# Layer 0 scan: B rows in f32, y's clip on ScalarE, and side work on GpSimd

## What was changed

The bf16 parts, the selection and the steps that build them are gone; a matmul with one column of the f32 identity, spread over 128 columns, takes the row of B from the f32 rows. y's lower bound is a ReLU on ScalarE that reads PSUM, and the upper one is part of the product with z. The last product with C is done by VectorE in two chunks, and the last y in four pieces. GpSimd bounds z and multiplies the second sequence's dt by u. TensorE adds a unit's product one unit later, and there are four slots for these products.

```diff
         wog = sb("wog", [P, B, ET, D], ctx=ctx)
-        bc3 = sb("bc3", [3 * 2 * DS, NTOK], BF16, ctx=ctx)
         bcr = xn[:].rearrange("p t d -> p (t d)")[32:64, :]
-        sel = sb("sel", [3 * 2 * DS, DS, P], BF16, ctx=ctx)
-        DA_SLOTS, H_SLOTS, G_SLOTS = 3, 3, 2
+        DA_SLOTS, H_SLOTS, G_SLOTS = 3, 3, 4
         dA = sb("dA", [P, DA_SLOTS, S], ctx=ctx)
...
         taps = dA[:, 0, 0:KC * P].rearrange("p (k n) -> p k n", k=KC)
-        twice = gs[:].rearrange("p s n -> p (s n)")
+        twice = gs[:, 0:2, :].rearrange("p s n -> p (s n)")
         free = xp[:].rearrange("p e b n -> p (e b n)")
...
         xdbl_mm, xdbl_out, dt_mm, dt_out = sem("xdbl_mm"), sem("xdbl_out"), sem("dt_mm"), sem("dt_out")
-        bc_out, softp, rows_step = sem("bc_out"), sem("softp"), sem("rows_step")
+        bc_out, softp, y_clip = sem("bc_out"), sem("softp"), sem("y_clip")
         bc_saved, brow, brow_in, crow = sem("bc_saved"), sem("brow"), sem("brow_in"), [sem("crow0"), sem("crow1")]
...
         y_step, y_mm = sem("y_step"), sem("y_mm")
-        TAPS, SKIP, SEL, NEGA = KC, KC + ET, KC + ET + 1, KC + ET + 2
-        ROWS, YSTEP = 5, 2 * ET
+        TAPS, SKIP, NEGA = KC, KC + ET, KC + ET + 1
...
         EXP_AT, LN_AT = {0: CPB, 1: CPB + 1}, 4
-        PART_AT, REST_AT = {3: 0, 7: 1, 11: 2}, {6: 1, 10: 2}
-        BOUND_AT = {15 + 2 * i: i for i in range(B * ET)}
+        LAST = NU - 1
+        def pieces(b):
+            if b < B - 1:
+                return [(e, slice(b * S, (b + 1) * S),
+                         ps[:, 4 + e * CPB:4 + (e + 1) * CPB, :].rearrange("p a n -> p (a n)")) for e in range(ET)]
+            return [(e, chunk(b * CPB + hf), ps[:, 4 + e * CPB + hf, :]) for e in range(ET) for hf in range(CPB)]
...
                 if b > 0:
-                    pe.wait_ge(y_step, YSTEP * (b - 1) + ET)
+                    pe.wait_ge(y_clip, ET)
                 pe.matmul(ps[:, 4 + e * CPB + hf, :], skip[:, e, :], u[:, e, t0:t0 + CH], start=True, stop=False)
             def b_row(q):
                 b, n, e = units[q]
-                pe.wait_ge(l0_const, SEL)
-                pe.wait_ge(rows_step, ROWS * (b + 1))
+                pe.wait_ge(bc_out, CPB * (b + 1))
                 if q >= 2:
...
                 for hf in range(CPB):
-                    i = pe.matmul(pair(q)[:, hf, :], sel[:, n, :], bc3[:, b * S + hf * CH:b * S + (hf + 1) * CH],
-                                  start=True, stop=True)
+                    i = pe.matmul(pair(q)[:, hf, :], ident[32:64, 32 + n:33 + n].to_broadcast([2 * DS, P]),
+                                  bcr[:, b * S + hf * CH:b * S + (hf + 1) * CH], start=True, stop=True)
                 i.then_inc(brow, 1)
             def outputs(b, hf):
                 bank = y_bank(b, hf)
-                pe.wait_ge(y_step, YSTEP * (b + 1))
+                pe.wait_ge(y_step, ET if b == 0 else ET + CPB + ET * (hf + 1))
                 pe.wait_ge(l0_wog, B)
...
             b_row(1)
-            for q in range(NU + 1):
+            for q in range(NU + 2):
                 if q + 2 == U_OUT:
...
                     b_row(q + 2)
-                p = q - 1
+                p = q - 2
                 if p >= 0:
...
                             skip_product(b, e, hf)
-                    pe.wait_ge(times_c, p + 1)
+                    if p < LAST:
+                        pe.wait_ge(times_c, p + 1)
                     for hf in range(CPB):
+                        if p == LAST:
+                            pe.wait_ge(y_step, ET + hf + 1)
                         i = pe.matmul(ps[:, 4 + e * CPB + hf, :], ident[:], gs[:, p % G_SLOTS, hf * CH:(hf + 1) * CH],
                                       start=False, stop=n == DS - 1)
-                    i.then_inc(acc, 1)
+                        if p == LAST or hf == CPB - 1:
+                            i.then_inc(acc, 1)
             for hf in range(CPB):
...
             delta(0)
-            rest_bc(0, 1)
             delta(1)
             clip_u(2)
-            rest_bc(0, 2)
             clip_u(3)
...
-        def part_bc(b, i):
-            part = 2 * DS
-            cols = slice(b * S, (b + 1) * S)
-            if i == 0:
-                ac.wait_ge(bc_out, CPB * (b + 1))
-            else:
-                ac.wait_ge(rows_step, ROWS * b + 2 * i)
-            ac.activation(bc3[i * part:(i + 1) * part, cols], bcr[:, cols], ACT.Copy).then_inc(rows_step, 1)
-        def rest_bc(b, i):
-            part = 2 * DS
-            cols = slice(b * S, (b + 1) * S)
-            dv.wait_ge(rows_step, ROWS * b + 2 * i - 1)
-            if i == 1:
-                dv.wait_ge(bc_saved, 16 * (b + 1))
-            dv.tensor_tensor(bcr[:, cols], bcr[:, cols], bc3[(i - 1) * part:i * part, cols],
-                             ALU.subtract).then_inc(rows_step, 1)
...
             dv.tensor_scalar(dt[:, :, cols], dt[:, :, cols], 1e-4, 20.0, ALU.max, ALU.min).then_inc(dt_out, 1)
-            dv.wait_ge(dt_out, DT[b] + 1)
-            dv.tensor_tensor(dtu[:, :, cols], dt[:, :, cols], u[:, :, cols], ALU.mult).then_inc(dt_out, 1)
+            if b == 0:
+                dv.wait_ge(dt_out, DT[b] + 1)
+                dv.tensor_tensor(dtu[:, :, cols], dt[:, :, cols], u[:, :, cols], ALU.mult).then_inc(dt_out, 1)
...
-            def clip_y(b):
-                dv.wait_ge(acc, per_b * (b + 1))
-                for e in range(ET):
-                    dv.tensor_scalar(u[:, e, cols_of(b)],
-                                     ps[:, 4 + e * CPB:4 + (e + 1) * CPB, :].rearrange("p a n -> p (a n)"),
-                                     0.0, 1.0, ALU.max, ALU.min).then_inc(y_step, 1)
-            def gate_y(b):
+            def last_times_c():
+                dv.wait_ge(crow[(B * DS - 1) % 2], 16 * (B * DS // 2))
+                dv.wait_ge(acc, LAST - G_SLOTS + 1)
+                dv.wait_ge(scanned, NU)
+                for hf in range(CPB):
+                    part = slice(hf * CH, (hf + 1) * CH)
+                    dv.tensor_tensor(gs[:, LAST % G_SLOTS, part], hs[:, LAST % H_SLOTS, part],
+                                     cs[:, (B * DS - 1) % 2, part], ALU.mult).then_inc(y_step, 1)
+            def gate_y(b, i):
+                e, cols, _ = pieces(b)[i]
                 dv.wait_ge(xz_z, GZ + ET * (b + 1))
-                for e in range(ET):
-                    dst = u[:, e, cols_of(b)]
-                    dv.wait_ge(y_step, YSTEP * b + e + 1)
-                    dv.scalar_tensor_tensor(dst, gz[:, e, cols_of(b)], SILU_1, dst, ALU.min, ALU.mult).then_inc(y_step, 1)
+                dv.wait_ge(y_clip, ET * b + i + 1)
+                dv.scalar_tensor_tensor(u[:, e, cols], u[:, e, cols], 1.0, gz[:, e, cols], ALU.min, ALU.mult).then_inc(y_step, 1)
...
                 scan(q + 1)
-                if q == per_b:
-                    clip_y(0)
                 if q + 1 == U_OUT:
...
                         multiply(nxt)
-                if q in REST_AT:
-                    rest_bc(1, REST_AT[q])
                 if q == 14:
                     rows_dt(1)
-                if q == per_b:
-                    gate_y(0)
+                if q == per_b + 2:
+                    for e in range(ET):
+                        gate_y(0, e)
                 if q == per_b + 16:
                     quantise_weight(2)
-            clip_y(1)
-            gate_y(1)
-            for c in range((B - 1) * CPB):
-                normalise(1, c)
+            last_times_c()
+            normalise(1, 0)
+            for hf in range(CPB):
+                for e in range(ET):
+                    gate_y(1, e * CPB + hf)
+            normalise(1, 1)
             for hf in range(CPB):
...
                 ac.activation(skip[:, e, :], ident[:], ACT.Copy, scale=vec[:, e, 6:7]).then_inc(l0_const, 1)
-            ac.activation(sel[:], w["c_l0_sel"][:, 0:DS].unsqueeze(2).to_broadcast([96, DS, P]), ACT.Copy).then_inc(l0_const, 1)
             def silu_u(c):
...
             copy_bc(1)
-            part_bc(0, 0)
             silu_u(2)
             silu_z(3)
-            part_bc(0, 1)
             silu_z(4)
...
                 silu_z(i)
-            part_bc(0, 2)
             first = slice(0, S)
...
+            def clip_y(b):
+                for i, (e, cols, banks) in enumerate(pieces(b)):
+                    if b < B - 1:
+                        ac.wait_ge(acc, per_b * (b + 1))
+                    else:
+                        ac.wait_ge(acc, LAST if e == 0 else LAST + i - CPB + 1)
+                    ac.activation(u[:, e, cols], banks, ACT.Relu).then_inc(y_clip, 1)
...
                         soft_ln(c, chunk(c))
-                if q in PART_AT:
-                    part_bc(1, PART_AT[q])
-                if q in BOUND_AT:
-                    b, e = divmod(BOUND_AT[q], ET)
-                    part = gz[:, e, cols_of(b)]
-                    ac.wait_ge(xz_z, GZ)
-                    ac.activation(part, part, ACT.Relu).then_inc(xz_z, 1)
+                if q == per_b + 1:
```

(19 more changed lines are left out.)

## What the kernel has to compute

```python
dt = clip(softplus(einsum(dt, W_dt) + b_dt), 1e-4, 20.0)
def step(h, inp):
    u_t, dt_t, B_t, C_t = inp
    dA = exp(-dt_t[..., None] * A)
    h = dA * h + (dt_t * u_t)[..., None] * B_t[:, None, :]
    return h, einsum('bdn,bn->bd', h, C_t)
y = _bound(ys + x * D)            # _bound is clip to 0..1
y = _bound(y * silu(z))           # z is bounded to 0..1 before
out = einsum('bld,ed->ble', y, W_out)
```

## Where the time went without the edit

| What | Value |
|---|---|
| time, median of 3 runs | 1268.87 us (1261.62 to 1270.02) |
| time of the profiled execution | 1268.58 us |
| its span in the profile | 1267.3 us |
| busy over the span: PE, DVE, ACT, POOL | 901.3, 897.2, 514.9, 534.7 us |
| scans of the 64 units | from 85.51 to 314.34 us |
| B row by TensorE from the bf16 parts | 96 matmuls, mean 414 ns |
| last scan of layer 0 | starts 312.07, takes 2.27 us |

### Profiler output for the unedited kernel

One profiled execution on the slowest core, in us unless ns is written; L12 is line 12 of the kernel. 1 busy time (PEld: TensorE's weight loads), 2 busy tenths in 40 slices (PEclk: granted clock), 3 DMA queues, 4 the chain that ended last, 5 costly groups with the idle time before them and its releaser, 6 DMA issues.

```text
span 1267.3 us, 17688 instructions
## 1 busy us (share of the span) xinstructions
PE 901.3 (71%) x5111; PEld 528.2 (42%) x5111; DVE 897.2 (71%) x1580; ACT 514.9 (41%) x1072; POOL 534.7 (42%) x473
## 2 busy tenths in 40 slices
PE   6977676767565876668888888769894660558782
PEld 3523222322444553222223332549794430448682
DVE  6689999999899557878877873564454689972233
ACT  3464433222122343336766677434353650123222
POOL 2058797879401223301112211244543686235543
PEclk9879799889878888769988999769997795669896
DMA  8022233322000300411111100331102000011113
GB/s 292 5 86 101 84 133 109 107 98 85 0 1 1 133 1 25 125 26 27 27 27 27 26 4 2 139 117 33 41 27 83 1 1 0 1 46 38 42 32 113
DMA packets 35018, 71.68 MB, mean 57 GB/s; under 512 B 9520, under 2 KB 17208, under 8 KB 33904
## 3 DMA queue, kind: packets, MB, share of 16 engines
q1 hardware_dynamic: 29680, 60.10, 14.5%
q0 software_dynamic: 4096, 8.35, 2.2%
q10 hardware_dynamic: 1152, 2.10, 0.4%
HBM read 59.63 MB, written 12.85 MB: 57 GB/s over the span
## 4 chain that ended last, share of the span: by engine, by line
PE 42%; DVE 30%; issue 11%; ACT 8%; DMA 3%; POOL 3%; another core or an unknown queue 1%; SPq 1%; DVEq 0%; ACTq 0%; POOLq 0%
PE ps L2809 9%; PE ps L2818 5%; PE ps L1832 5%; PE ps L1814 4%; DVE sb_hs L729 3%; PE ps L602 3%; DVE sb_l_mxp L1946 2%; PE ps L1759 2%; DVE sb_xn L168 2%; DVE sb_stats L145 2%; DVE ps L715 2%; ACT sb_l_rc L2239 2%; PE ps L1767 1%; ACT sb_l_pT L1889 1%
## 5 line engine op out<-in xcount | busy, mean ns | idle before, releaser
L1946 DVE TENSOR_REDUCE sb_l_mxp<-ps 128x2 f32<-128x1024 f32 (+3 forms) x152 | 171.6, 1164 | 42.7 <-PE ps L1759 41.7
L903 POOL TENSOR_TENSOR sb_gs<-sb_hs,sb_xp 128x1024 f32<-128x1024 f32 x64 | 149.7, 2353 | 42.9 <-DVE sb_hs L729 23.1
L602 PE MATMUL ps<-sb_gs,sb_ident 128*128 128x512 f32 x256 | 135.8, 661 | 10.7 <-POOL sb_gs L903 10.7
L1889 ACT ACTIVATE sb_l_pT<-ps 128x512 f32<-128x512 f32 (+3 forms) x256 | 111.4, 519 | 77.7 <-PE ps L1814 76.6
L2809 PE MATMUL ps<-sb_hT,sb_f_shared 128*128 x936 | 128.3, 290 | 12.8 <-ACT sb_f_shared L2826 6.8
L2809 PEld LDWEIGHTS ps<-sb_hT,sb_f_shared 128*128 128x128 f32 x936 | 117.6, 202 | 20.9 <-issue 20.6
L2879 DVE SCALAR_TENSOR_TENSOR sb_f_rows<-ps,sb_f_mask,sb_f_rows 128x128 f32 x78 | 27.4, 351 | 116.2 <-PE ps L2818 61.2
L729 DVE TENSOR_TENSOR_SCAN sb_hs<-sb_dA,ps 128x1024 f32<-128x1024 f32 x48 | 107.9, 2276 | 0.5
L1814 PE MATMUL ps<-sb_l_qk 51*128 51x512 bf16 (+3 forms) x384 | 89.6, 337 | 19.1 <-ACT sb_l_pT L1889 7.8
L2907 POOL DMA_INDIRECT moe_y<-sb_f_rows,sb_f_rowi x64 | 63.9, 998 | 82.4 <-DVE sb_f_rows L2879 67.7
L2818 PE MATMUL ps<-sb_sw_f_out,sb_f_hid 128*128 x624 | 87.1, 285 | 13.3 <-ACT sb_f_hid L2848 11.6
(11 more groups left out here) (393 smaller groups left out, 1918.7 us busy)
## 6 DMA issues: line engine op xcount, KB each, us to landing
sb_xp<-l_bc SPq DMA_DIRECT2D x48, 512.0 KB, 3.6
sb_sw_f_in<-w_f_in SPq DMA_DIRECT2D x2, 2048.0 KB, 10.3
sb_sw_f_out<-w_f_out SPq DMA_DIRECT2D x2, 2048.0 KB, 13.3
sb_l_qk<-spill SPq DMA_DIRECT2D x112, 32.0 KB
spill<-sb_l_parts SPq DMA_DIRECT2D x12, 256.0 KB, 3.0
moe_y<-c_f_zero SPq DMA_DIRECT2D x1, 2048.0 KB, 9.7
sb_sw_f_up<-w_f_up SPq DMA_DIRECT2D x1, 2048.0 KB, 11.9
moe_h<-sb_f_rows SPq DMA_DIRECT2D x8, 256.0 KB, 4.8
```

The lines of the kernel that those rows point to most:

```text
L602: i = pe.matmul(ps[:, 4 + e * CPB + hf, :], ident[:], gs[:, p % G_SLOTS, hf * CH:(hf + 1) * CH], start=False, stop=n == DS - 1)
L903: gp.tensor_tensor(gs[:, q % G_SLOTS, :], hs[:, q % H_SLOTS, :], cs[:, k % 2, :], ALU.mult).then_inc(times_c, 1)
L1889: ac.activation(pT[e % 3][:, h, 0:width], ps[:, bank[n_bank], 0:width], ACT.Exp, scale=L2_SCALE).then_inc(exped, 1)
L1946: dv.tensor_reduce(dst, src, AX_X, ALU.max).then_inc(max_out, 1)
```

## Measured

The edit cost 4.1% of the run time.

The changed kernel takes 1315.4 us, median of 10 runs (1309.72 to 1319.3), against 1261.96 us (1258.17 to 1270.02, 10 runs) of the kernel before on the same chips: ratio 1.0408, 95% interval 1.0378 to 1.0438. The profiled execution of the changed kernel took 1313.14 us, its span is 1311.9 us.

A forecast was written before the change was run, and what follows sets the result against it. The prediction took VectorE to bound the scan: 9.5 us saved inside the stage, 2 before it and 5 at the end, less 3 and 1.5 us of new waits, is 12 us less: 1257 us, range 1248 to 1266.

The forecast's parts named there:

- the price of a row on TensorE: Scan stage: f32 matmul 0.5 us a bank, 1.0 us a unit at the high clock; waits for B rows grow 1.5 us.
- just fits: Scan stage: at the high clock a unit's 1.0 us f32 row fits beside VectorE's 1.2 us product; at the low clock not.
- The price of the other side: Scan stage, strongest way to a slower kernel: TensorE and GpSimd fall behind, about 1278 us; slower by over 1% given 0.05.
- TensorE falling behind: Scan stage, low clock: f32 rows and sums fill nearly a whole unit, each of 16 pairs of products waits 1 us more.
- GpSimd's backlog: Scan stage, part of the slower case: GpSimd's late work stops the scan for 8 us more.
- VectorE's savings inside the stage: Scan stage: two subtractions (2 x 1.6), dt times u (3.4), first clip of y (2 x 1.2), wait 0.4: 9.5 us less.
- the forecast 3 us of waits through GpSimd: Scan stage: GpSimd's two new products with u and z's bounds can't all be hidden, 3 us of waits on VectorE.
- The end: Last scan's end to first output product: 4 us in halves on VectorE and ScalarE instead of 9.3, 5 us less.
- The chain ahead of the scan: Before the scan stage: VectorE and ScalarE lose the first sequence's same work, 2 us of it on the chain into softplus.

## Afterwards

### Why the prediction was wrong

**The main cause is the price of a row on TensorE.** The prediction took an f32 matmul on 512 columns for 0.5 us and a unit's row of B for 1.0 us, and let VectorE's waits for rows grow by 1.5 us. The row costs 1.98 us at the high clock (2.4 GHz) and 3.75 at the low one (1.2 GHz); from the bf16 parts it had cost 0.59 at the high one. The waits grew by 60 us, from 8.8 to 68.5. Put into the kernel before alone, the f32 rows took it from 1262.35 to 1323.33 us; with the bf16 rows put back, the otherwise changed kernel took 1255.96 us.

**How the price could have been read.** In the kernel before, the group of the sums (the products with C, added to y) and one row from the bf16 parts were:

```profile
L602 PE MATMUL ps<-sb_gs,sb_ident 128*128 128x512 f32 x256 | 135.8, 661 | 10.7 <-POOL sb_gs L903 10.7
...
181.23 0.59 PE L569 MATMUL ps<-sb_bc,sb_sel 96*128 96x512 bf16 x2
```

The 1.98 us that the prediction read as four matmuls were one unit's sum, which is two matmul calls on f32: the group counts 256 records (entries of the profile) for 64 units with two calls each, so a call is two records. The bf16 row, with one record a call, took 0.59 us a unit. A record of the f32 row adds 0.43 us at the high clock, and two make 0.86 us a bank, against 0.22 us for bf16 (1.03 less 0.59 us, over the two matmuls more of a row issued twice). That is 3.9 times as much. The Trainium skill, FP8 and Floating Point Precision, section TensorE Precision Notes, says that true FP32 takes four passes through the array; the durations agree with it, 0.86 against 0.22 us, though the trace shows two records and not four.

**That a row "just fits" beside VectorE's 1.2 us product was wrong twice.** First by the price. Second by the order: a sum of 1.98 us stands between the two rows of a pair in TensorE's program. Even at the predicted price it didn't fit: with each bf16 matmul of a row issued twice in the kernel before, a row took 1.03 us, the second product of a pair waited 1.04 us, the waits for rows came to 18.2 us, and the kernel took some 5 us more. In the changed kernel, with both rows put ahead of both sums and the same work, the ratio to the kernel before fell from 1.0408 to 1.0279, and the wait in the pair from 2.60 to 1.16 us. Then TensorE was busy 19.66 of 20 us in places, at a granted clock of 0.78, so capacity was what was left there. At the high clock seven blocks of 1.91 us (three rows and four sums) are 13.4 us for four units; in quiet stretches of the kernel before, the starts of every fourth scan lie 12.2 to 13.1 us apart. So TensorE's work alone outlasts VectorE's. In the changed kernel as it stands TensorE is not full, though: it waited 38.2 us for scans while VectorE waited 68.5 us for rows, each held up by the other in turn. Where its clock is at the lower level the rows are dearest: there one took 3.75 us.

**The price of the other side.** The prediction named TensorE falling behind as the strongest way to a slower kernel, with 1 us more in each of 16 pairs, 8 us from GpSimd's backlog and 1278 us in all. That TensorE falls behind was right. It was mis-sized: nine of the fifteen distances between the starts of every fourth scan are 15.1 to 16.6 us, and the stage is 50.8 us longer, 3.2 us for each of the 16 groups of four units. GpSimd's backlog hardly came: the trace of the changed kernel's scan shows no wait of VectorE for GpSimd, only two gates beside one of its products that took 4.69 us instead of 2.35.

**VectorE's savings inside the stage, forecast at 9.5 us.** The work did leave VectorE, but in the changed kernel VectorE no longer set the pace. The forecast took means of groups, 3.4 us for dt times u and 1.6 for a subtraction; inside the stage they had taken 4.31 us, and 1.60 and 2.06. With bf16 rows back, and the subtractions with them, some 7 us of the savings remained, and the stage still took 229.6 us against 228.8: the forecast 3 us of waits through GpSimd were more like 8 (2.8 for GpSimd's products, 4.4 in one scan, and 1.3 for ScalarE, of which it isn't shown that GpSimd was behind it). That run had three slots for the products with C, not four, so part of the 2.8 may be its own.

**The end, forecast 5 us shorter.** This held. With the bf16 rows it was 4.7 us from the last scan to the first output product instead of 9.3; in the changed kernel 7.2, as TensorE first had sums to catch up with.

**The chain ahead of the scan, forecast 2 us shorter.** In the changed kernel the clamp of dt started 1.4 us earlier and the first product with a row of B 2.0 us earlier (81.27 instead of 83.25 us), as forecast; yet the first scan started 0.2 us later. The first two f32 rows took 7.16 us at the lower clock, and the second product waited 2.06 us for its own, so the price of the rows took this gain too.

### What to carry to other kernels

Before a matmul's type is changed, divide the records in its group by the calls in the source, and price a call, not a record; here that alone was the difference between 1 and 2 us a unit. Price a step in the stage where it stands, and not by the mean of its group: dt times u had a mean of 3.4 us and took 2.58 and 4.31. Then add up one period of the engine that gets the work, at both levels of its clock: TensorE had 26 of 40 us busy, which looked like room, but three rows and four sums at the new price are more than VectorE's period. And in an engine that runs in order, the time until the second row is row plus whatever stands between the rows, so the place of the filler work matters as much as its amount.

### What had not been expected of the hardware

- **Less work, lower clock.** With 56 of the 128 matmul calls of the sums left out of the changed kernel, the granted clock over 85 to 315 us was 0.61 against 0.88, and in two stretches it stood at 0.50 while TensorE was busy 18.9 of 20 us; the kernel took 1333.96 us, in one run. With both rows of a pair ahead of both sums the clock fell too, to 0.80, with TensorE busy 213 of these 230 us instead of 197. What made it fall wasn't tried apart.
- **A scan that waits for GpSimd.** The one scan with both operands in SBUF took 6.62 us with the bf16 rows and the rest of the change, and 2.27 us in the kernel before. It was issued at 219.80 us, within three GpSimd products that ran from 217.29 to 224.28; that end plus 2.27 us is 226.55, and it ended at 226.42. The product that ran when it was issued ended at 221.9, and the next one, which started then, went ahead of it too. In the kernel before the same scan started at 224.35, just as GpSimd's products ended (224.39), and ran its usual time. The Trainium skill, SBUF — State Buffer, section SBUF: two separate sides, calls the port pair that VectorE and GpSimd share an exclusive lock, which a VectorE instruction with two SBUF inputs needs and whoever starts first keeps; the trace agrees in that the scan stood still for 4.4 us beside products that had started before it ran. The other 63 scans of that run have an operand in PSUM and took 2.27 to 2.28 us on average. In the changed kernel the same scan came first, and the GpSimd product that started 0.37 us after it took 4.04 us instead of 2.38:

```profile
255.32 2.27 DVE L717 TENSOR_TENSOR_SCAN sb_hs<-sb_dA,sb_gin 128x1024 f32<-128x1024 f32 x1
...
255.69 4.04 POOL L907 TENSOR_TENSOR sb_gs<-sb_hs,sb_xp 128x1024 f32<-128x1024 f32 x1 [3.04 <-PE ps L609]
```

- **GpSimd's clamp is dearer than its product.** In the changed kernel a tensor_scalar with max and min on 128 x 1024 f32 took 3.62 us on average, the product of two tensors of that size 2.38 us.
